# The engines' instruction orders of a four-layer graph network: from a model run with measured durations in place of sorted nominal times

**Profiler page.** How to read it: one execution, slowest core, us unless ns; L and a number is a source line. 1 busy time by engine, 2 the same in 40 slices (tenths; PEclk the granted TensorE clock), 3 DMA queues, 4 the chain that set the end, 5 groups by cost and what they waited for, 6 DMA issues and landing times. The chain is left out here.

```text
span 3000.5 us, 48247 instructions
## 1 busy us (share of the span) xinstructions
PE 1976.1 (66%) x18048; PEld 1353.1 (45%) x18048; DVE 1597.5 (53%) x3208; ACT 1412.8 (47%) x2732; POOL 2106.3 (70%) x1582
## 2 busy tenths in 40 slices
PE   2778888887355555657587777777757777777600
PEld 1445454444223333333465555655445555555500
DVE  3211101001756566664678767765376666656499
ACT  2444444444344444445356555555534445545343
POOL 6487777776778778776787777765678888887600
PEclk9855555555555555555567766655566566666555
DMA  8535444442766676764799888876765555555499
GB/s 289 146 67 116 97 88 96 98 96 23 231 195 161 185 200 192 208 181 77 110 119 113 111 95 103 115 89 85 51 199 142 146 155 147 151 145 143 80 392 369
DMA packets 384321, 435.44 MB, mean 145 GB/s; under 512 B 266730, under 2 KB 293162, under 8 KB 383578
## 3 DMA queue, kind: packets, MB, share of 16 engines
q1 hardware_dynamic: 86874, 271.57, 27.4%
q0 software_dynamic: 137984, 49.47, 21.9%
q10 hardware_dynamic: 159232, 111.32, 15.5%
HBM read 224.78 MB, written 228.40 MB: 151 GB/s over the span
## 5 line engine op out<-in xcount | busy, mean ns | idle before, releaser
L838 PE MATMUL ps<-key_bits 17*128 17x512 bf16 x784 | 404.0, 568 | 364.5 <-ACT key_bits L656 260.8
L665 ACT ACTIVATE same<-ps,less 128x512 bf16<-128x512 f32 x784 | 513.1, 683 | 239.6 <-PE ps L838 224.2
L575 POOL DMA_INDIRECT table<-to_add,src_to x196 | 319.7, 1631 | 150.5 <-ACT to_add L609 98.9
L575 POOL DMA_INDIRECT table<-to_add,dst_to x196 | 317.0, 1617 | 148.8 <-issue 84.8
L799 PE MATMUL ps<-parts,same 128*128 128x49 bf16 (+1 forms) x9408 | 412.3, 215 | 13.8 <-ACT same L665 9.1
L799 PEld LDWEIGHTS ps<-parts,same 128*128 128x128 bf16 x9408 | 402.2, 118 | 35.6 <-issue 22.6
L575 POOL DMA_INDIRECT sums<-to_add,src_to x196 | 320.3, 1634 | 88.9 <-issue 76.9
L575 POOL DMA_INDIRECT sums<-to_add,dst_to x196 | 327.0, 1668 | 78.0 <-issue 59.8
L838 PEld LDWEIGHTS ps<-key_bits 17*128 17x128 bf16 x784 | 63.1, 100 | 623.0 <-ACT key_bits L656 306.1
L873 PE MATMUL ps<-wide,turned 96*128 96x96 f32 x1176 | 234.3, 372 | 69.5 <-ACT turned L641 69.4
L993 DVE SCALAR_TENSOR_TENSOR aim_tmp<-dst_seen,dst_dump 128x4 f32<-128x4 f32 x49 | 8.0, 163 | 509.2 <-ACT dst_seen L661 509.2
(11 more groups left out here) (165 smaller groups left out, 3586.9 us busy)
## 6 DMA issues: line engine op xcount, KB each, us to landing
table<-bulk_rows SPq DMA_DIRECT2D x56, 1015.0 KB
bulk_rows<-table SPq DMA_DIRECT2D x56, 1015.0 KB
table<-nodes ACTq DMA_DIRECT2D x8, 2548.0 KB
bulk_rows<-table SPq DMA_DIRECT2D x56, 364.0 KB
sums<-bulk_rows SPq DMA_DIRECT2D x56, 343.0 KB
bulk_rows<-sums SPq DMA_DIRECT2D x56, 343.0 KB
table<-bout ACTq DMA_DIRECT2D x56, 343.0 KB
sums<-bulk_rows SPq DMA_DIRECT2D x56, 336.0 KB
```

What stands on the lines that cost most here:

```text
L575: pool.indirect_dma_start(out=to, out_offset=bass.IndirectOffsetOnAxis(ap=key[:, t:t + 1], axis=0), in_=to_add[:, gg % STAGED, k * width:( ...
L665: act.activation(same[:, gg % SAME, int(stage[5]), :], filled, ACT.Relu, bias=less_16[:, :]).then_inc(s_emptied, 1)
L838: last = pe.matmul(fill(m), lhsT=key_bits[:, gg % 2, j * P:(j + 1) * P], rhs=key_bits[:, gg % 2, :], start=True, stop=True)
```

**Timings so far.**

| stretch, us | what | PE busy | DVE busy | ACT busy | POOL busy | PEclk | DMA share |
|---|---|---|---|---|---|---|---|
| 0 to 127 | up to the first add | 51.76 | 40.52 | 39.13 | 64.61 | 1.00 | 0.72 |
| 127 to 743 | layer 0, first add to last group | 506.77 | 66.69 | 266.30 | 446.88 | 0.52 | 0.44 |
| 797 to 1420 | layer 1, the same | 361.52 | 385.64 | 296.57 | 485.77 | 0.50 | 0.65 |
| 1488 to 2161 | layer 2, the same | 510.15 | 470.26 | 374.34 | 477.10 | 0.64 | 0.84 |
| 2212 to 2838 | layer 3, the same | 462.17 | 388.45 | 307.26 | 498.37 | 0.63 | 0.56 |
| 2848 to 3000 | last node update | 0.00 | 143.03 | 59.88 | 0.00 | 0.50 | 1.00 |

**Task.**

```python
# x: 100000 nodes x 48; 25000 edges src -> dst, dst sorted; out = four layers
x = layernorm(x + segment_sum(x[src] * w[:, None], dst))                        # layer 0
gate = silu(attr @ W1.T + b1) @ W2.T + b2                                       # layer 1
gate += sum(emb[type[src]] * (emb[type[dst]] @ adaptW.T), -1)
msg = gate * x[dst] * (cutoff(w) * mult[dst])[:, None]
agg = segment_sum(msg, src) / clip(segment_sum(mult[dst], src))
x = layernorm(x + (layernorm(x + agg) * gamma + beta))
x = layernorm(x + segment_sum(w[:, None] * x[dst], src) @ weight2 + bias2)   # layer 2
h = x @ W3                                                                      # layer 3, with self loops
x = layernorm(x + segment_sum(h[src] * norm[:, None], dst) + b3)
```

**Patch.** plan() becomes a run of a model: every stage has a duration, the stages and buffers that it needs, and a due time worked out from the layer's start (FIRST, PERIOD). When an engine of the model is free, it takes the ready stage with the earliest due time among those whose buffers are free; the order in which stages are taken is the engine's list. GpSimd's list comes out of the same run: pulls are spread over the groups up to four before the layer's end, and an add is put in when its staged sums are there. Gates and lookups are released after the table copy (COPIED). The first fill of a sums table waits for that copy. The instructions themselves stay.

```diff
-PULL, ADD, LAND = 1.3, 7.6, (2.6, 2.6, 0.0, 2.6)
-COPIED = 85.0
-PULLS = (3, 4, 4, 4)
+PULL, ADD, LAND, LANDED = 1.3, 7.75, (1.7, 2.0, 0.0, 1.7), 2.2
+COPIED, COPY_PULL = 88.0, 2.7
+SIGNAL, LOADED, STORED = 0.15, (5.0, 5.0, 7.0, 6.0), 7.0
+FIRST, PERIOD, MARGIN = (95.0, 45.0, 50.0, 42.0), (12.6, 13.0, 13.3, 13.0), 5.0
+LATEST = 4
 BEGUN = ((1, 3), (2,), (), ())
-APART = 4.2
-WINDOW = 0.9
-
...
+PARTS = [("part0", "ACT", 0.5), ("rest", "DVE", 1.2), ("part1", "ACT", 0.5)]
+LOOKUP = [("hot", "DVE", 1.2), ("turn hot", "PE", 1.1), ("copy hot", "ACT", 1.0), ("look", "PE", 0.8)]
+MATCH = (("bits", 0.6, 0.6), ("equal0", 0.6, 0.7), ("equal1", 0.6, 0.7), ("equal2", 0.6, 0.7), ("equal3", 0.6, 0.7))
+COUNT = (("strict", 1.9, 0.7), ("seen", 0.5, 0.2))
+IN_WINDOWS = ("turn hot", *(x[0] for x in MATCH + COUNT))
+EDGE_STAGES = ([("message", "DVE", 0.8), *PARTS],
...
+    def put(what, cost, due, after, release=0.0):
+        cost_of[what], urgency[what], ready[what] = cost, due, release
+        left = [(other, delay) for other, delay in after if other not in ended]
+        for other, delay in after:
+            if other in ended:
+                ready[what] = max(ready[what], ended[other] + delay)
+        missing[what] = len(left)
+        for other, delay in left:
+            followers.setdefault(other, []).append((what, delay))
+        if not left:
+            at(ready[what], "ready", what)
+    def finish(what, now):
+        ended[what] = now
+        for other, delay in followers.pop(what, ()):
+            ready[other] = max(ready[other], now + delay)
+            missing[other] -= 1
+            if not missing[other]:
+                at(max(now, ready[other]), "ready", other)
+    def chain(layer, kind, k, stages, due, after, release=0.0):
+        late, front = sum(x[2] + SIGNAL for x in stages), None
         for name, engine, cost in stages:
-            if name in ("turn gamma", "turn weight"):
-                slot = math.ceil(start / APART)
-                while slot in products:
-                    slot += 1
-                products.add(slot)
-                start = slot * APART
-            put(start, engine, layer, kind, k, name)
-            start += cost
-            ends[name] = start
-        return ends, start
-
-    now, matched = 8.0, 0.0
+            what = (engine, layer, kind, k, name)
+            needs = list(after.get(name, ()))
+            if front and name not in SIDE_BRANCH:
+                needs.append((front, SIGNAL))
+            if k:
+                needs.append(((engine, layer, kind, k - 1, name), 0.0))
+            put(what, cost, due - late, needs, 0.0 if front else release)
+            late -= cost + SIGNAL
+            front = what
+        return front
+    SIDE_BRANCH = ("hot",)
+    def may(what):
+        engine, layer, kind, k, stage = what
+        if stage in IN_WINDOWS and engine == "PE":
+            return len(windows) - count["emptied"] < 2
+        if (stage in IN_WINDOWS or stage == "copy hot") and engine == "ACT":
+            return windows[count["entered"]] == (layer, kind, k, stage.replace("copy", "turn"))
+        if stage in ("turn gamma", "turn weight"):
+            return len(turned) == count["copied"]
+        if stage in ("copy gamma", "copy weight"):
+            return count["copied"] - count["made"] < 2
+        if stage in ("gamma", "weight"):
+            return turned[count["made"]] == (layer, kind, k, stage) and count["made"] == count["taken"]
+        return True
+    def dispatch(now):
+        for engine, of in waiting.items():
+            if busy[engine]:
+                continue
+            for entry in sorted(of):
+                what = entry[1]
+                if may(what):
+                    break
+            else:
+                continue
+            of.remove(entry)
+            busy[engine] = True
+            orders[engine].append(what[1:])
+            stage = what[4]
+            if stage in IN_WINDOWS and engine == "PE":
+                windows.append(what[1:])
+            elif stage in IN_WINDOWS or stage == "copy hot":
+                count["entered"] += engine == "ACT"
+            elif stage in ("turn gamma", "turn weight"):
+                turned.append((*what[1:4], stage[5:]))
+            at(now + cost_of[what], "free", what)
+    def free(what, now):
+        busy[what[0]] = False
+        stage = what[4]
+        if what[0] == "ACT" and (stage in IN_WINDOWS or stage == "copy hot"):
+            count["emptied"] += 1
+        for name, of in (("copied", ("copy gamma", "copy weight")), ("made", ("gamma", "weight")), ("taken", ("take gamma", "take weight"))):
+            count[name] += stage in of
+        finish(what, now)
...
+        put(("PE", layer, "group", g, "sums"), 2.2, due - 2.8,
+            [(("ACT", layer, "group", g, "equal3"), SIGNAL), (("DVE", layer, "edge", b, "rest"), SIGNAL),
+             (("ACT", layer, "edge", b, "part0"), SIGNAL), (("ACT", layer, "edge", b, "part1"), SIGNAL)]
+            + of("ACT", 2, "stage") + of("PE", 1, "sums"))
+        put(("ACT", layer, "group", g, "stage"), 0.35, due - 0.5,
+            [(("PE", layer, "group", g, "sums"), SIGNAL)] + ([(("added", gg - STAGED), SIGNAL)] if gg >= STAGED else []))
...
+    def gate(j, due):
+        def of(engine, back, stage, delay=SIGNAL):
+            return [((engine, 0, "gate", j - back, stage), delay)] if j >= back else []
+
+        put(("SP", 0, "gate", j, "load"), 0.5, due - 15, of("PE", 2, "hidden"), max(COPIED, due - 15))
+        put(("PE", 0, "gate", j, "hidden"), 3.3, due - 9, of("SP", 0, "load", LOADED[0]) + of("ACT", 1, "hidden"))
+        put(("ACT", 0, "gate", j, "hidden"), 1.0, due - 5.5, of("PE", 0, "hidden") + of("PE", 1, "out"))
+        put(("PE", 0, "gate", j, "out"), 3.3, due - 4.4, of("ACT", 0, "hidden") + of("ACT", 1, "out"))
+        put(("ACT", 0, "gate", j, "out"), 0.8, due - 0.8, of("PE", 0, "out") + of("ACT", 1, "out", STORED))
+
...
-            if ready <= now and last_add + LAND[layer] <= now and (since >= PULLS[layer] or not may_pull()):
-                pool_order.append((layer, "group", g))
-                stages = MATCH + (COUNT if layer < 2 else ())
-                at = now - 11 - WINDOW * len(stages)
-                if g < SAME:
-                    at = begin - 30 + 7 * g if layer else 24 + 7 * g
-                at = max(at, matched + 0.5)
-                for stage in stages:
-                    put(at, "PE", layer, "group", g, stage)
-                    at += WINDOW
-                    put(at, "ACT", layer, "group", g, stage)
-                matched = at
-                if layer < 2:
-                    put(at + 0.5, "DVE", layer, "group", g, "aim")
-                put(now - 8, "PE", layer, "group", g, "sums")
-                put(now - 3, "ACT", layer, "group", g, "stage")
-                now += ADD
-                last_add, since, g = now, 0, g + 1
...
-                used[j] = ends[BULK_FREES[layer]]
+                due = begin + 12 + length + 10 + (end - begin - 30 - length) / CHUNKS * j
+                chunk(layer, j, due, due - length - 18, head)
...
-                at = 30 + (end - 60) / BLOCKS * j
-                put(at - 12, "SP", layer, "gate", j, "load")
-                put(at, "PE", layer, "gate", j, "hidden")
-                put(at + 1.5, "ACT", layer, "gate", j, "hidden")
-                put(at + 3.2, "PE", layer, "gate", j, "out")
-                put(at + 6.5, "ACT", layer, "gate", j, "out")
+                gate(j, COPIED + 25 + (end - COPIED - 60) / BLOCKS * j)
+            for b in range(BATCHES):
+                look(b, COPIED + 25 + (end - COPIED - 60) / BATCHES * b, COPIED)
         for to in BEGUN[layer]:
-            since = COPIED if layer == 0 else begin + 10
+            since = COPIED + 2 if layer == 0 else begin + 10
             for j in range(CHUNKS):
...
+        def pull_next():
+            gb = BATCHES * layer + batch_of(pulled // GROUP)
+            old = gb - ROW_BUFFERS
+            return pulled < TILES and (old < 0 or ("DVE", old // BATCHES, "edge", old % BATCHES, FREES_ROWS[old // BATCHES]) in ended)
+        def enough():
+            spread = math.ceil((TILES - head_pulls) * g / (GROUPS - LATEST))
+            return not pull_next() or not g or pulled >= min(TILES, head_pulls + spread)
+        def group_next():
+            return (("ACT", layer, "group", g, "stage") in ended and (layer > 1 or ("DVE", layer, "group", g, "aim") in ended)
+                    and now >= added + LAND[layer] and (layer or now >= COPIED))
...
+        while g < GROUPS or not idle:
+            if idle:
+                if g < GROUPS and group_next() and enough():
+                    pool_order.append((layer, "group", g))
+                    head_pulls = head_pulls or pulled
+                    idle, added = False, now + ADD
+                    at(added, "pool", None)
+                    at(added + LAND[layer], "poke", None)
```

(230 more changed lines are left out.)

29 lines of the change are left out of this document (11 added, 18 removed).

**Outcome.** Change in run time: -4.5%.

The kernel takes 2873.43 us (median of four runs, 2872.03 to 2873.63) against 3007.66 us for the kernel before beside it: a ratio of 0.9552 with a 95% interval of 0.9536 to 0.9569, 134 us less. The forecast was 2920 us with a range of 2880 to 2975: the direction is right, the size is not, and the time lies outside the range.

The account below looks back on a forecast made before the run. The prediction took GpSimd's one-after-the-other indirect transfers to set the four layers' time. Savings of 20 (head), 45 (layer 2), 10 (rest of layer 0) and 15 (pulls) made 90 us: 3010 - 90 = 2920 us, range 2880 to 2975.

Parts of the forecast that it names:

- What bounds the kernel: All four layers: GpSimd's serial gathers and adds need about 645 us a layer; no order removes that or touches the last 152 us.
- Layer 2: GpSimd's 98.9 us of waits for ScalarE's staging in layer 2: 45 us expected to go through better order.
- The head of layer 0: Before layer 0's first add, 20.54 us late: lookups and gates put behind the table's copy save about 20 us.
- The rest of layer 0: The 35 us of waits for staging left to layer 0: 10 us expected to go.
- Spreading the pulls: Layer ends: pulls between adds cover landing waits of 2.38 us, about three more groups in three layers; 15 us with small changes.
- The strongest way to the other side: Early-placed background stages block urgent ones: layer 2's waits grow 49 us, only the head's 20 saved, 3040 us; slower: chance 0.11.

**Why the prediction was right in direction and too small.**

A few words first. A pull is a gather of one tile's rows by GpSimd. Staging is ScalarE's copy of a group's sums into to_add, from which GpSimd then adds them to a table. Each engine's list is the fixed order of its stages.

The main cause of the 134 us: the lists of TensorE, VectorE and ScalarE now put a stage where its inputs and buffers will be there, so that the sums of a group are staged before GpSimd comes for them. With GpSimd's list put back to the old one the kernel still took 2882.36 us; with GpSimd's new list and the other engines' lists sorted as before it took 3073.25 us. The whole gain needs the model and the measured durations together: the model with nominal durations took 3019.94 us (28 us of its loss lie in the last node update, whose list the model does not make), the sorted list with measured durations 3110.63 us, against some 3000 before (2990.58 to 3007.66, the medians beside the runs). Layer 2's gain alone needs only the model: with nominal durations that layer still took 665.3 us, against 666.4 after and 742.7 before; the measured durations pay in layers 0, 1 and 3. Choosing the most urgent stage hardly matters: with the first ready one the kernel took 2874.71 us. Not told apart is which part of the model does it, that an engine is busy with one stage at a time or that a stage waits for its buffers.

The forecast added up four savings: 20 us in layer 0's head, 45 in layer 2, 10 in the rest of layer 0 and 15 from spreading the pulls. Measured in the profiled executions were 32.9, 76.4 and 28.6 us, and a loss of 9.9 us in layers 1 and 3. The largest miss is layer 2's term.

Point by point:

- **What bounds the kernel.** The prediction said that GpSimd's transfers set a layer's time, some 645 us of them, and that only its standing can go. That holds: its busy time is 2106 us before and 2105 after, and layer 2, with hardly any wait left, takes 666 us. It also said that no order touches the last node update; none shortened it (155.6 us before, 154.8 after), but the list sorted by nominal durations with 0.15 us between stages lengthened it to 183.0 us.
- **Layer 2.** "I expect 45 us of it to go", out of 98.9 us of waits for staging: this is the step that failed most, a term mis-sized by 31 us. The layer became 76.4 us shorter and 7.7 us of those waits are left. The prediction kept half of them because products share one buffer and pass three engines, but no row had shown the buffer as the limit, and the engines had room (TensorE was busy for 510 of 673 us before and is for 503 of 613 after). After the change ScalarE's staging waits 50.4 us for GpSimd's adds to land instead.
- **The head of layer 0.** The prediction gave 20 us for putting lookups and gates behind the table's copy. The first add came 33 us earlier; with gates and lookups put back beside the copy it was 26 us later and the kernel 22 us slower. The mechanism was right and the size low. The forecast counted the last wait before the first add (20.54 us) alone. Beside it GpSimd's pulls wait less for row buffers, as its waits before and then after show, and five pulls of 1.25 us each moved behind the first add. The latter saves the layer nothing, so some 26 us of the 33 are the head's own.

```profile
POOL rows L550 <- DVE src_type L1064: 22.8, 2, 11.5
```

```profile
POOL rows L756 <- DVE src_type L1270: 16.7, 2, 11.1
```

- **The rest of layer 0.** 10 us were forecast and 28.6 came (61.5 less 32.9). This term was mis-sized, though those waits were counted right ("the 35 us of such waits that are left to layer 0"): 22 of the 35 us went, and the count left out waits that the view calls "issue". Here are the two longest in the kernel before, in order of time, with what TensorE and ScalarE did ahead of the first and the staging ahead of the second:

```profile
432.60 2.16 PE L799 MATMUL ps<-parts,same 128*128 128x49 bf16 x48
...
437.94 1.00 ACT L617 ACTIVATE bdev<-ps,b_sb 48x896 f32<-48x896 f32 x1 [5.02 <-PE ps L774]
...
443.80 0.69 ACT L665 ACTIVATE same<-ps,less 128x512 bf16<-128x512 f32 x1 [2.57 <-PE ps L838]
444.38 0.33 ACT L609 ACTIVATE to_add<-ps 128x196 f32<-128x196 f32 x1
...
445.80 1.62 POOL L575 DMA_INDIRECT table<-to_add,dst_to  x1 [4.46 <-issue]
...
589.56 0.33 ACT L609 ACTIVATE to_add<-ps 128x196 f32<-128x196 f32 x1
...
590.65 1.62 POOL L575 DMA_INDIRECT table<-to_add,dst_to  x1 [5.02 <-issue]
```

  The sums were done at 434.76 us (432.60 + 2.16), but staging stood in ScalarE's list behind a gate stage that waited 5.02 us for TensorE and a matching stage that waited 2.57, and ran at 444.38; the add followed. So this "issue" was late staging too, and the second add started within 0.8 us of its staging's end in the same way; the others were not followed. GpSimd's waits ahead of the adds of layer 0, from the first add to the layer's end, before (127 to 752 us) and then after (94 to 690 us):

```profile
POOL table L575 <- issue: 84.8, 178, 5.0
...
POOL table L575 <- DVE src_to L994: 5.0, 1, 5.0
```

```profile
POOL table L781 <- issue: 56.7, 186, 0.3
...
POOL table L781 <- DVE dst_to L1200: 19.4, 4, 5.6
POOL table L781 <- ACT to_add L815: 12.8, 4, 5.5
```

  An add that waits for nothing shows 0.3 us of "issue". So 31 of the 84.8 us before were real waits, and after the change none of that kind is left. Against that, the last groups of the layer, which have no pulls between them now, wait 14 us longer for VectorE, which works out the rows that an add goes to (dst_to).

- **Spreading the pulls.** The prediction gave 15 us for pulls spread to four groups before a layer's end. That step is wrong, for the list does not do it: 29 groups at the ends of the four layers have no pulls left between them, against 24 before (6, 3, 12 and 8 against 2, 7, 9 and 6). The new code holds an add back until enough pulls are out, but it holds no pull back, so where staging is not ready the pulls run ahead. In layer 1, where four more groups were covered, adds waited for landing earlier in the layer, up to 4.7 us with four pulls between, and their waits for landing are 10.8 us in all against 11.0 before. Layers 1 and 3 became 3.4 and 6.5 us longer; why is not shown. With GpSimd's old list and the other lists of the model layer 3 took 675.6 us instead of 678.1 and layer 2 656.1 instead of 666.4, but layer 1 698.5 instead of 681.7, with 46.1 us of late staging. So GpSimd's new list pays in layer 1 alone, by fitting the other lists and not by covering landings.
- **The strongest way to the other side.** It was that layer 2's waits grow by half, for 3040 us, since an engine takes its list strictly in order. It did not happen here, but another change did it: with the sorted list kept and only measured durations put into it, layer 2 had 142.0 us of such waits and the kernel took 3110.63 us.

The page "Perfetto Trace Analysis" of the Trainium skill says, under Optimization Strategy, to find the gaps on the engine to be optimised and to see what each waits for. Here the gaps on GpSimd named most of the gain: 98.9 us of waits for staging in layer 2, and in layer 0 some 31 us more that only showed once the waits called "issue" were counted too.

**What to carry to other kernels.**

Where every engine works through a fixed list, make the lists by running a model of the engines that takes a stage only when its inputs and buffers are there, and feed it durations from a trace; here either half alone left the kernel 0.8 to 4.1% slower than before, and both made it 4.5% faster. Which ready stage comes first mattered far less. In a trace, do not pass over a wait without a named releaser: look at what the engines that feed it did just before. Where late waits look like a matter of order and no row shows a buffer as the limit, do not keep half of them back; here the engines were busy for about three quarters of the time at most, and keeping half back cost the forecast 31 us. And read a new list itself before crediting it with what its code aims at: the spread of the pulls could be counted.

**What the runs showed of the hardware.**

A 128 x 128 store on ScalarE's queue, issued behind the 8 table copies of 2548 KB, took over 50 us to land: with the lookups early it was issued at 30.30 us, and ScalarE, which needed its buffer again, stood for it until 84.14 us (27.18 and 84.21 us in the kernel before). It takes 0.4 us to issue; the run in which lookups and gates went back to that place had its first add 26 us later, of which the store's own share was not taken apart. The page "DMA: Bandwidth & Descriptors" of the Trainium skill, under Queues, rings and completion order, says that each DMA engine consumes the descriptors of a ring in order; these rows agree. No run put the store on another queue, so that the place behind the copies is the reason, and not the load of the copies on the DMA engines, is not shown.
